# Gate product with its maximum in one instruction, and router logits in one block a half

### What is the reference?

```python
logits = tokens @ router_w.T
topv, topi = jax.lax.top_k(logits, K)
w = jax.nn.softmax(topv, axis=-1)
gate = zeros.at[arange(T)[:, None], topi].add(w)
...
def act_qdq(x):
    qmax = 2.0 ** 15 - 1.0
    scale = maximum(max(abs(x)) / qmax, 1e-12)
    return clip(round(x / scale), -qmax - 1.0, qmax) * scale
def fixed_qdq_u16(x):
    return clip(round(x * 65536.0), 0.0, 65535.0) / 65536.0
x = act_qdq(x)
up = act_qdq(x @ lpbq_dequant(w_up).T)
gate = act_qdq(x @ lpbq_dequant(w_gate).T)
sig = fixed_qdq_u16(sigmoid(gate))
gate = act_qdq(gate * sig)
o = act_qdq(gate * up)
return o @ lpbq_dequant(w_down).T
```

### What does the change do?

Router: the high and the low part of the router weights lie side by side in one tile, `rw_both`, of 16 columns. For each tile one product streams all 16 columns against the high tokens, and one streams the 8 high columns against the low tokens, added to the first 8. The eight products of a half stand in one block, and the two expert units that stood between them follow as a pair (`first_pair`, which is four passes and then the two last passes). VectorE adds the two groups of 8 while it reads them from PSUM, by a reduction in place of the copy.

Gate: the product is written negated, and the same instruction keeps its maximum against 0, which is the size of the negative side of the product. The positive side grows with the integer `n`, as its sigmoid does, so its largest value is that of the largest integer: VectorE folds the three chunks of `ng` by int16 maxima into `npos` (the tile `nx`, no longer used by then), down to 256 columns and one reduction; ScalarE takes sigmoid and rounding of that one value a partition, and VectorE multiplies the two and puts the result as a fourth column beside the three others. The sign of `unit["p"]` is turned to match the negated product. In VectorE's queue the up maxima 0 to 3 come before the sigmoid's rounding of chunk 0, 4 after it and 5 after the first int16 maximum. ScalarE's queue gets a wait for the largest integer, ahead of the up values 2 to 5.

```diff
@@ -132,8 +132,8 @@
         sc = sb("sc", [128, HALVES, TILES, CTX])
         prT = sb("prT", [128, HALVES, TPB, D])
 
-        rw_hi = sb("rw_hi", [128, EXPERTS], f32r)
-        rw_lo = sb("rw_lo", [128, EXPERTS], f32r)
+        rw_both = sb("rw_both", [128, 2 * EXPERTS], f32r)
+        rw_hi, rw_lo = (rw_both[:, k * EXPERTS:(k + 1) * EXPERTS] for k in range(2))
         NT = HALVES * TILES
         lg_ = sb("lg", [128, NT, EXPERTS])
         best_ = sb("best", [128, NT, EXPERTS])
@@ -226,6 +226,10 @@
         floor = {k: sb(f"floor_{k}", [128, 1]) for k in "gpo"}
         floor["u"] = floor["g"]
         tscale = sb("tscale", [128, 1])
+        npos = nx
+        largest_n = sb("largest_n", [128, 1])
+        largest_s = sb("largest_s", [128, 1])
+        largest_q = sb("largest_q", [128, 1], u16)
         table_load = sb("table_load", [1, 2])
         par_load = sb("par_load", [128, 2])
         wp_t = sb("wp_t", [128, D])
@@ -682,7 +688,7 @@
                 act.activation(half(nu[:, c, :], h), bank[gu_at(c, h)][:, :], ACT.Copy,
                                scale=mul["u"][:, :]).then_inc(nu_ready, 1)
 
-            times(unit["p"], scale["g"], 1.0 / SIG_STEPS)
+            times(unit["p"], scale["g"], -1.0 / SIG_STEPS)
             n = times(per_scale["g"], mul["g"], per_unit["g"][:, :])
             act.wait_ge(mul_ready["u"], 1)
             up_values(0)
@@ -691,6 +697,11 @@
             up_values(1)
             act.wait_ge(factor, n)
             act.activation(floor["p"][:, :], per_unit["p"][:, :], ACT.Copy, scale=QMIN_SCALE).then_inc(floor_p_ready, 1)
+            act.wait_ge(largest_n_ready, 1)
+            act.activation(largest_s[:, :], largest_n[:, :], ACT.Sigmoid, scale=scale["g"][:, :])\
+                .then_inc(largest_s_ready, 1)
+            act.wait_ge(largest_s_ready, 1)
+            act.activation(largest_q[:, :], largest_s[:, :], ACT.Copy, scale=SIG_STEPS).then_inc(largest_q_ready, 1)
             for n in range(2, IC * HALVES):
                 up_values(n)
             times(scale["u"], step_raw["u"], unit["u"][:, :])
@@ -887,7 +898,8 @@
 
                 lg, best, place, top1, top2, gate = router_tiles(h)
                 dve.wait_ge(lg_mm, h + 1)
-                dve.tensor_copy(lg, bank[2 + h][:, 0:TILES * EXPERTS].rearrange("p (t e) -> p t e", e=EXPERTS))\
+                dve.tensor_reduce(lg, bank[2 + h][:, 0:TILES * 2 * EXPERTS].rearrange(
+                    "p (t k e) -> p t e k", k=2, e=EXPERTS), X, ALU.add)\
                     .then_inc(lg_read, 1)
                 dve.wait_ge(lg_read, h + 1)
                 for t in range(TILES):
@@ -945,8 +957,8 @@
             dve.wait_ge(x_in[0], 16)
             statistics(xin, 0)
             rstd_of(1)
-            link(dve.tensor_copy(rw_hi[:, :], A("rwT", EXPERTS)))
-            dve.tensor_tensor(rw_lo[:, :], A("rwT", EXPERTS), rw_hi[:, :].bitcast(f32), ALU.subtract)\
+            link(dve.tensor_copy(rw_hi, A("rwT", EXPERTS)))
+            dve.tensor_tensor(rw_lo, A("rwT", EXPERTS), rw_hi.bitcast(f32), ALU.subtract)\
                 .then_inc(rw_ready, 1)
             scores_less_max(0, scores_max(0))
             dve.wait_ge(x_in[1], 16)
@@ -1190,29 +1202,49 @@
                 return step(dve.tensor_scalar(sq[:, c, :], sg[:, c, :], SIG_STEPS, None, ALU.mult))
 
             def gate_product(c, n):
+
                 if n:
                     dve.wait_ge(dve_step, n)
-                return step(dve.tensor_tensor(pg[:, c, :], ng[:, c, :], sq[:, c, :], ALU.mult))
-
-            product_max("u", 0)
-
-            product_max("u", 1)
-            product_max("u", 2)
+                step(dve.tensor_tensor_reduce(pg[:, c, :], ng[:, c, :], sq[:, c, :], -1.0, 0.0, ALU.mult, ALU.max,
+                                              accum_out=amax["p"][:, c:c + 1]))
+
+            def larger(out, a, b):
+                return step(dve.tensor_tensor(out, a, b, ALU.max))
+
+            def largest_steps(n):
+
+                dve.wait_ge(ng_ready, IC)
+                dve.wait_ge(dve_step, n)
+                n = larger(npos[:, :], npos[:, :], ng[:, IC - 1, :])
+                width = TOKENS // 2
+                while width >= 256:
+                    dve.wait_ge(dve_step, n)
+                    n = larger(npos[:, 0:width], npos[:, 0:width], npos[:, width:2 * width])
+                    width //= 2
+                dve.wait_ge(dve_step, n)
+                dve.tensor_reduce(largest_n[:, :], npos[:, 0:256], X, ALU.max).then_inc(largest_n_ready, 1)
+
+            def largest_product():
+                dve.wait_ge(largest_q_ready, 1)
+                step(dve.tensor_tensor(amax["p"][:, IC:IC + 1], largest_n[:, :], largest_q[:, :], ALU.mult))
+
+            for n in range(4):
+                product_max("u", n)
             n = sigmoid_steps(0)
-            product_max("u", 3)
-            n = gate_product(0, n)
             product_max("u", 4)
-            chunk_max("p", pg, 0, n)
+            gate_product(0, n)
+            dve.wait_ge(ng_ready, 2)
+            m = larger(npos[:, :], ng[:, 0, :], ng[:, 1, :])
             product_max("u", 5)
             max_over("u", IC * HALVES)
             dve.wait_ge(sq_ready, 1)
-            m = gate_product(1, None)
+            gate_product(1, None)
             multiplier("u")
-            chunk_max("p", pg, 1, m)
+            largest_steps(m)
             dve.wait_ge(sq_ready, 2)
-            m = gate_product(2, None)
-            chunk_max("p", pg, 2, m)
-            max_over("p", IC)
+            gate_product(2, None)
+            largest_product()
+            max_over("p", IC + 1)
             dve.wait_ge(floor_p_ready, 1)
             multiplier("p")
             dve.wait_ge(mul_ready["p"], 1)
@@ -1387,17 +1419,14 @@
             def z_unit(p):
                 z_passes(p, (0, 1, 2))
 
-            def logits(h, beside):
+            def logits(h):
                 pe.wait_ge(xlo_ready, h + 1)
                 for t in range(TILES):
                     k = slice(h * HT + t * D, h * HT + (t + 1) * D)
-                    at = t * EXPERTS
-                    last = three(bank[2 + h][:, at:at + EXPERTS], xhi[:, k], xlo[:, k], rw_hi[:, :], rw_lo[:, :],
-                                 True, True)
-                    if t < TILES - 1:
-                        z_passes(beside[t // 2], (0, 1) if t % 2 == 0 else (2,))
+                    at = t * 2 * EXPERTS
+                    mm(bank[2 + h][:, at:at + 2 * EXPERTS], xhi[:, k], rw_both[:, :], start=True, stop=False)
+                    last = mm(bank[2 + h][:, at:at + EXPERTS], xlo[:, k], rw_hi, start=False, stop=True)
                 last.then_inc(lg_mm, 1)
-                z_passes(beside[1], (2,))
 
             def first_pair(p):
                 for k in (p, p + 1):
@@ -1459,7 +1488,8 @@
             pe.wait_ge(rw_ready, 1)
             pe.wait_ge(k1_ready, 2)
             pe.wait_ge(pv_read, HALVES)
-            logits(0, (2, 3))
+            logits(0)
+            first_pair(2)
             y_first(0)
             y_first(1)
             normalised(bank[1], 4)
@@ -1467,7 +1497,8 @@
             y_first(3)
             gate_columns(0)
             first_pair(4)
-            logits(1, (6, 7))
+            logits(1)
+            first_pair(6)
             y_first(4)
             y_first(5)
             z_unit(8)
```

More of the change, by code:

```diff
@@ L287, in build @@
             sem, ("ng_ready", "sg_ready", "sq_ready", "nu_ready", "n4_ready", "ohi_ready", "olo_ready"))
+        largest_n_ready, largest_s_ready, largest_q_ready = map(
+            sem, ("largest_n_ready", "largest_s_ready", "largest_q_ready"))
         centre_ready, wqc_mm, wqc_ready, q_read = map(sem, ("centre_ready", "wqc_mm", "wqc_ready", "q_read"))
```

### What does the profiler show before the change?

One profiled execution on the slowest core, in us unless ns is written; L12 is line 12 of the kernel. 1 busy time (PEld: TensorE's weight loads), 2 busy tenths in 40 slices (PEclk: granted clock), 3 DMA queues, 4 the chain that ended last, 5 costly groups with the idle time before them and its releaser, 6 DMA issues.

```text
span 139.5 us, 1945 instructions
## 1 busy us (share of the span) xinstructions
PE 114.3 (82%) x590; PEld 81.5 (58%) x590; DVE 115.0 (82%) x326; ACT 83.4 (60%) x157; POOL 38.5 (28%) x59
## 2 busy tenths in 40 slices
PE   6999999999999989999999998785999300067990
PEld 4686768476565658777564877663878100044670
DVE  5799985998419999999768698779778899799872
ACT  3542495835765666987443514258978999860640
POOL 1009302320469900099200832632021002100100
PEclk9999999999999999999999999999999975557999
DMA  4996000001159722122000000000000000000004
GB/s 124 305 414 275 0 0 0 0 0 35 50 191 329 232 82 78 75 75 75 5 0 0 0 2 0 0 5 2 0 0 0 0 2 0 0 0 0 0 5 150
DMA packets 4413, 8.76 MB, mean 63 GB/s; under 512 B 417, under 2 KB 1825, under 8 KB 4146
## 3 DMA queue, kind: packets, MB, share of 16 engines
q1 hardware_dynamic: 4400, 8.62, 17.8%
q10 hardware_dynamic: 2, 0.00, 0.0%
HBM read 8.07 MB, written 0.56 MB: 62 GB/s over the span
## 4 chain that ended last, share of the span: by engine, by line
PE 40%; DVE 26%; issue 10%; DMA 10%; ACT 6%; POOL 4%; SPq 2%; DVEq 0%; POOLq 0%
DMA q_exp<-gates 6%; PE bank L1428 5%; PE bank L1380 4%; PE bank L1385 4%; PE bank L1414 4%; PE bank L1382 4%; PE bank L1288 3%; DMA stream<-in_x 3%; DVE amax_p L1159 2%; PE bank L1285 2%; POOL q_soft L484 2%; PE bank L1611 2%; PE bank L1270 2%; DVE amax_g L1150 2%; PE bank L1284 2%
## 5 line engine op out<-in xcount | busy, mean ns | idle before, releaser
L1264 PE MATMUL bank<-zero 128*128 128x256 f16 x112 | 18.1, 314 | 16.3 <-ACT ng L700 14.0
L560 ACT ACTIVATE hidden<-bank 128x512 f32<-128x512 f32 x32 | 18.5, 592 | 11.8 <-PE bank L1385 10.6
L1264 PEld LDWEIGHTS bank<-zero 128*128 128x128 f16 x112 | 12.2, 113 | 19.8 <-ACT ng L700 14.5
L1380 PE MATMUL bank<-xhi,we_hi 128*128 128x512 f32 x32 | 17.3, 540 | 0.0
L986 DVE TENSOR_TENSOR hidden<-hidden,q_exp 128x512 f32<-128x512 f32 x12 | 10.2, 877 | 4.8 <-DMA q_exp<-gates 2.9
L1382 PE MATMUL bank<-xhi,we_lo 128*128 128x512 f32 x32 | 12.6, 395 | 0.0
L1385 PE MATMUL bank<-xlo,we_hi 128*128 128x512 f32 x32 | 12.6, 405 | 0.0
L1428 PE MATMUL bank<-hidden,wexp 128*128 128x512 f32 x24 | 11.9, 592 | 0.0
L426 POOL TENSOR_TENSOR we_lo<-wexp,we_hi 128x256 fp32r<-128x256 f32 (+1 forms) x8 | 7.9, 1007 | 12.7 <-DVE gate L921 9.9
L566 ACT ACTIVATE high_parts<-hidden 128x512 fp32r<-128x512 f32 x12 | 7.6, 635 | 5.0 <-DVE hidden L986 4.9
L413 POOL TENSOR_TENSOR rstd<-var,neg_half 128x4 f32<-128x4 f32 x7 | 7.1, 1017 | 11.5 <-DVE var L752 11.5
(11 more groups left out here) (269 smaller groups left out, 297.9 us busy)
## 6 DMA issues: line engine op xcount, KB each, us to landing
wexp<-in_experts SPq DMA_DIRECT2D x2, 1024.0 KB, 8.5
q_exp<-gates SPq DMA_DIRECT2D x6, 256.0 KB, 3.2
q_soft<-gates SPq DMA_DIRECT2D x6, 256.0 KB, 3.6
wq<-in_lpbq SPq DMA_DIRECT2D x1, 576.0 KB, 10.5
stream<-in_x SPq DMA_DIRECT2D x2, 256.0 KB, 4.3
xn<-gates SPq DMA_DIRECT2D x1, 512.0 KB, 6.3
x<-gates SPq DMA_DIRECT2D x1, 512.0 KB, 7.2
pa<-in_packa SPq DMA_DIRECT2D x1, 325.0 KB, 3.1
```

The costliest lines, as they stand in the source:

```text
L560: act.activation(ge[p % NB][:, :], bank[4 + p % NB][:, :], ACT.Gelu).then_inc(gelu_done, 1)
L1264: mm(bank[b][:, 0:256], zero16[:, 0:128], zero16[:, 0:256], start=True, stop=True)
L1380: mm(out_, w_hi[e][:, k], half(xhi, h), start=True, stop=False)
```

### How fast was the old version?

| | us |
|---|---|
| median of 3 runs (lowest, highest) | 141.56 (141.3, 142.07) |
| the profiled execution's own time | 141.18 |
| its span, first to last instruction | 139.5 |
| TensorE busy | 114.3 |
| VectorE busy | 115.0 |
| ScalarE busy | 83.4 |
| POOL busy | 38.5 |
| mean granted TensorE clock | 0.951 of full |

### Did it help?

Faster: a run takes 1.0% less time than it did.

The changed kernel takes 139.8 us as the median of 4 runs (139.58 to 141.33), the kernel before 141.66 beside it; the ratio is 0.9897 with a 95% interval of 0.9851 to 0.9943. In a second comparison, e3, the pair was 139.98 and 141.63, ratio 0.9874 (0.9829 to 0.992). The profiled execution took 139.58, with a span of 137.8.

What follows compares the result with a forecast made beforehand. TensorE was taken to bound the router and VectorE's queue the gate. Router 0.8 plus gate 1.0 gave 1.8 us less, from 141.4 to 139.6 us (chance 0.60); range 138.9 to 141.2.

Steps and rivals of the forecast that it cites:

- VectorE's queue bounds the gate, TensorE's the router.: TensorE works without a gap from 29 to 49 us; at the gate VectorE is late, ScalarE has 1.17 us slack.
- Fewer changes from short to long passes save 0.16 in half 0 and 0.08 in half 1.: Router on TensorE: half 0's changes cost 0.27 us; one block leaves a single change, put at 0.11.
- ScalarE takes back part in half 0 (0.34 left).: Router: unit 2's later gelu delays ScalarE, so the first expert's copy gains 0.34 us, not TensorE's 0.60.
- Rival D: Router's block gives nothing that lasts, as ScalarE is delayed and row DMAs hold their time; 140.4 us, chance 0.10.
- A gain at the gates' DMA is a gain at the end.: Behind the router's gates no outside transfer fixes the time, so the router's 0.8 us lasts to the end.
- The fused product at 1.22 + 0.08.: Gate on VectorE: multiply and maximum in one over 1024 elements takes 1.22 us plus 0.08 for the accumulator's read.
- Rival C: Gate: the fused product takes two cycles an element, adding 3.2 us on VectorE's queue; 142.5 us, chance 0.12.
- The int16 maxima at half the plain product's time.: Gate on VectorE: added int16 maxima take 0.694 us over 1024 elements, 0.43 over 512, 0.29 over 256.
- Rival B: Gate: int16 maxima run at the plain product's rate, 1.43 us more on VectorE; 140.8 us, chance 0.15.
- ScalarE is late next, at the second product with up: 1.0 of 1.26 handed on.: Gate: rounding starts 1.26 us earlier, but ScalarE's n3 of chunk 1 holds VectorE's next product, leaving 1.0.
- The clock costs nothing.: TensorE's rise to 2.4 GHz comes near 127.1, ahead of the down products: cost 0, or 0.3 if late.
- the rounding near 119.1: Sign at the gate: the product's first rounding starts near 119.1, which is 119.86 less the router's 0.8.

Runs made afterwards that it cites:

- e3: The changed kernel once more with no edit, as the measure for the other runs; 139.98 us, ratio 0.9874 to the kernel before.
- e7: Changed kernel with the running maximum npos kept in 32-bit floats instead of int16; ratio 0.9924 to the kernel before.
- e5: Kernel before with the router's short products in one block a half, but still three separate products a tile; 140.84 us, executed once.
- e6: Kernel before with router weights side by side, two products a tile, left between the expert passes; 140.62 us, executed once.
- e4: Changed kernel with ScalarE's two factors of up moved behind the two roundings n3; 139.83 us, ratio 0.9887 to the kernel before.
- e9: As e8, with ScalarE's two instructions on the largest integer moved directly behind its first up value; 139.41 us, ratio 0.9821 to the kernel before.
- e8: Changed kernel, up factors behind both n3 roundings, last up value between them, u's multiplier behind the second int16 maximum; ratio 0.9826 to the kernel before.
- e1: Kernel before with only the router's part of the change, the gate's part as before; ratio 0.9945 to the kernel before.

### Why was the prediction right, step by step?

- *VectorE's queue bounds the gate, TensorE's the router.* Right: taking work from these moved the end, and e7 gave the gate's gain back by adding work to VectorE. ("Full to 119.9" was not quite so: in the kernel before VectorE also waited 0.25 for POOL at 116.01. The wait is still there at 0.24, so the gain didn't hang on it.)
- *A short product costs 0.11 us.* Right (0.89 for eight). *Fewer changes from short to long passes save 0.16 in half 0 and 0.08 in half 1.* Wrong: e5 gives 0.02. TensorE saved 0.47 and 0.46, not 0.60 and 0.52. Of the 0.27 that I took for such changes 0.16 was no cost at all: I had the short products from the timeline and the end from the chain, which starts the y product 0.16 later. The remaining 0.11 is nearly all kept in one block, because the two steps that make up a change cancel (e6 above).
- *ScalarE takes back part in half 0 (0.34 left).* Wrong: the copy of the first expert came 0.46 earlier, with all of TensorE's gain. I had the gelus right (their pair at 23.87, which is 23.43 less the 0.44 of the late start, against 23.45) and each step behind was some hundredths shorter. This error and the one above point opposite ways and cancel: 0.92 to the gates' DMA, 0.86 worked out, 0.8 taken. That the router's term came out so near is luck. Rival D falls with it, since nothing of the 0.92 was lost on the way (next point).
- *A gain at the gates' DMA is a gain at the end.* Right: 0.92 at the DMA, 0.90 at VectorE's first product, 0.96 on VectorE from the first low tokens to those of the feed-forward (81.29 and 80.33).
- *The fused product at 1.22 + 0.08.* Right for the first, 1.215 and 0.084. The second I added to the queue, but the instruction behind starts with the accumulator's read (111.50 both): it costs nothing there. That is most of the 0.17 by which the rounding came 1.43 earlier and not 1.26. Rival C, two cycles an element and 2.28 us, falls. The Trainium skill's rule (Vector Engine (DVE) Microarchitecture Reference, section 7) of half throughput for two sources that are not bf16 doesn't describe this instruction on int16 and uint16. The profile calls it CUSTOM_DVE_ANT_0; whether that is the form the page means, no run shows.
- *The int16 maxima at half the plain product's time.* Right: 0.69, 0.42, 0.29. My argument, 6 bytes moved per element as against 8, is not shown: e7 changed bytes and types at once. The Trainium skill (VectorE: DVE Perf Modes, the perf-mode tier table) has double rate for two-input instructions on bf16 tiles. The int16 rows here are nearly twice as fast as the plain rate (0.69 against 1.22 for 1024), and e7's with a 32-bit output aren't. Rival B is what e7 made: 1.34 to the rounding, where 1.43 had been worked out.
- *ScalarE is late next, at the second product with up: 1.0 of 1.26 handed on.* Right in place and nearly in size: 1.08 of 1.43, with 0.27 of idle there, and e4 took it away.
- *The clock costs nothing.* Right for the changed kernel, with 0.99 us before and 1.00 after from the rounding of `o` to the first down product. The reason given, that the rise moves with the first warming product, isn't borne out: that product came 0.8 earlier (122.56 for 123.36), the rise by more than 1 (within the half microsecond from 125.5, for that from 127), and in the other runs it lay anywhere from 125 to 129. The range's 0.3 for a late rise was a real thing: e9 paid 0.58.
- *The sum:* 1.8 predicted; the timelines show 2.0, the medians 1.86, the ratio with its interval 0.8 to 2.1. The sign "the rounding near 119.1" was met at 119.15 by luck: less the late start of 0.44 it is 118.71, as both parts gave more than I had put down. The gates' DMA, less the same 0.44, is at 35.71, against "near 35.8".

### What carries over to other kernels?

Where the same largest value can be had from a monotone function of a cheaper largest value, the full pass over the product goes; put the small operations that this needs on another engine where its queue has just passed, not where they happen to be written: in e8 half a microsecond hung on two instructions of one element. When an engine off the bound has no bracket of idle, take it as the next bound and look at what in its queue nobody waits for (e4). Warming products are a queue as well, and can make the thing they warm for late (e9); that fewer of them pay is likely, but not shown.

### What did the runs show of the hardware that I had not expected?

The start of an execution varies. TensorE's first products on the data, in the kernel before and in the changed one:

```profile
3.99 0.85 PE L1336 MATMUL bank<-pa 128*128 128x256 f32 x2
4.91 0.63 PE L1270 MATMUL bank<-ident,stream 128*128 128x128 f32 x4
```

```profile
3.99 1.12 PE L1368 MATMUL bank<-pa 128*128 128x256 f32 x2
4.90 1.06 PE L1302 MATMUL bank<-ident,stream 128*128 128x128 f32 x4
```

The instructions and the granted clock (1.00) are the same, and so is the start of the first, but two passes of 256 columns took 0.85 and 1.12, four transposes 0.63 and 1.06. Over fourteen profiles the first logit product stood between 20.83 and 21.93, and kernels with the router's edit had both early and late ones (20.86 in e1, 21.93 in e3). The column of the granted clock doesn't show it; the cause is open, and I tried nothing for it. It is as large as either part of the change, so single total times of this kernel say little, while stretches behind a fixed instruction that have no transfer in them repeat to about 0.02 us: 12.37, 12.36, 12.36 for the changed gate, 21.57, 21.56, 21.56, 21.56 for the old one.

POOL's reduction over the partitions took 0.35 us when VectorE was still, and 1.25 to 1.26 beside a VectorE product with two inputs in SBUF, ending 0.2 behind it each time. Beside the int16 maximum of e8 it ended in the midst of it. So being held is not a matter of two inputs alone, or a short moment between two VectorE instructions is enough, or the types matter; the runs don't tell these apart.
